# A fused attention and expert block: value bias moved from TensorE to VectorE, hs to ScalarE, and steps reordered

## The chip, the core and the metric

The kernel runs on one core of a Trainium2 chip. The metric is the device time of one execution in microseconds (us), the median over the runs shown; lower is better. The engines named below are TensorE (PE: matmuls and transposes), VectorE (DVE), ScalarE (ACT), GpSimd (POOL) and SyncE (SP, which only issues transfers). Each has a queue of its own and works it off in order; one engine waits for another only through semaphores written out by hand.

## What is computed

A Flamingo-style block over 32 batch items, each with 112 tokens of width 256 and 375 context rows of width 256. Cut to what matters here:

```
n   = layernorm(x)                                   # called xn
qp  = relu(n @ Wq + bq);  kp = relu(ctx @ Wk + bk)
vp  = relu(ctx @ Wv + bv)                            # the value bias bv
lg  = relu(qp @ kp.T) / 16 + mask
x   = x + tanh(g0) * relu(lg @ vp)                   # called x2
hs  = layernorm(x)                                   # hs
Q, K, V = hs @ q_w + q_b, ...                        # 16 heads of 8
ao  = softmax(Q @ K.T / sqrt(8)) @ V
probs = softmax((ao @ o_w + o_b) @ router_w + router_b)
two best of 8 experts for each token, weights normalised
x   = x + tanh(g1) * (hs + 0.3 * sum of the two experts' gelu MLPs)
```

## The kernel before

The program has three parts. The first is a software pipeline over the 32 batch items, written as one function `iteration` per engine. The second handles tiles of 128 tokens sorted by expert, 63 of them. The third adds the results and writes them out. The change lies in the first part alone and in its ends.

In iteration i the engines work on several items at once. `live(k)` guards the steps of item i - k: item i + 1 has its layernorm and its context split into a high and a low part (`ctx_hi`, `ctx_lo`); item i gets keys, values, logits and x2; item i - 1 gets hs and its Q, K, V; item i - 2 its attention; item i - 3 the router logits and the choice of experts; item i - 4 its places in the expert lists and the scatter of its rows to memory. Iterations 6 to 29 are a hardware loop with two iterations in its body, the others are written out. After iteration 31 hand-written code (`last_...`) drains the pipeline.

What sets the order around the change is the order in which each engine's steps are written. TensorE's is: attention scores of item i - 2 (L541, three parts of four matmuls; the third reads `kx_lo`), context keys (L564), transposes of hs (L592) and ao (L599), values (L606 to L609), head transposes (L634), the router's small matmuls (L646 to L651), logits (L670), Q, K, V (L678, L680), head transposes (L634), transpose of xn (L692), output (L701), attention times V (L718), the next query (L524), and a last transpose (L739).

The value bias is a matmul of its own (L606), three for each item. It multiplies a matrix of ones with `bv_r`, which holds the bias in two rows (a rounded part and the rest), and it starts each PSUM accumulation group. `rest_of_setup` makes `bv_r` with five VectorE instructions. ScalarE then reads PSUM and writes `vp` with a relu (L980, L982).

VectorE makes hs (L1338) from x2, the mean `mv2` and `rstd2`, the last of which GpSimd makes (L1612, L1614). VectorE also copies `hsT` out of PSUM (L1223). In each iteration VectorE makes `slots` (L1242 to L1250), the places of the rows to be scattered; then the router's `lg` and `nmx` (L1255, L1257); then the attention logits `lgT` (L1260). GpSimd waits for `slots` before its two scatters (L1599). Behind these in its queue stand the four `kx_lo` instructions (L1608), which the third part of TensorE's scores in the next iteration reads.

ScalarE makes `xn` (L1012) behind the router's exponential `pe_` (L1006).

Of the kernel before, what the change touches and what calls it, by code (L numbers as in the profile page):

```python
# [22 lines left out]
SH = 4  # L23
# [42 lines left out]
def flamingo_block(nc, A, out):  # L66
# [15 lines left out]
    with ExitStack() as ctx:  # L82
# [24 lines left out]
        bv_r = sb("bv_r", [128, D], F32R)  # L107
        one_r = sb("one_r", [128, KP + 1], F32R)
# [53 lines left out]
        nmr = sb("nmr", [S, 2, 1])  # L162
        stats2 = sb("stats2", [S, 2, 6])
# [97 lines left out]
        s_bv = sem("s_bv")  # L261
# [17 lines left out]
        s_vpb = sem("s_vpb")  # L279
        s_vp_a = sem("s_vp_a")  # L280
# [19 lines left out]
        s_rstd2 = sem("s_rstd2")  # L300
        s_hs = sem("s_hs")
# [214 lines left out]
        def _(pe):  # L516
# [11 lines left out]
            def iteration(i, par, live):  # L528
# [41 lines left out]
                if live(0):  # L570
# [8 lines left out]
                    pe.wait_ge(s_vp_b, pos(i))  # L579
# [61 lines left out]
                if live(3) or live(4):  # L641
                    pe.wait_ge(s_vp_b, i + 1)
                if live(4):

                    pe.wait_ge(s_route, route(b(4), R_OH))
                    mm(pa[:, 1, P_EXP:P_EXP + E], tri[:, :], oh[:, u(4), :], start=True, stop=True)  # L646
                    last = mm(pa[:, 1, P_EXP + E:P_EXP + 2 * E], one[:, :], oh[:, u(4), :], start=True, stop=True)
                if live(3):

                    pe.wait_ge(s_aoT_sb, b(3) + 1)  # L650
                    last = mm(pa[0:S, 1, P_RT:P_RT + E], aoT[:, u(3), :], rwf[:, :], start=True, stop=True)  # L651
                if live(3) or live(4):
                    last.then_inc(s_rt, 1)
# [8 lines left out]
                if live(0):  # L662
# [9 lines left out]
                    last.then_inc(s_sc, 1)  # L672
                if live(1):
# [12 lines left out]
                if live(-1):  # L686

                    pe.wait_ge(s_xn, i + 2)
                    if live(0):
                        pe.wait_ge(s_vp_a, i + 1)  # L690
# [141 lines left out]
            pe.wait_ge(s_vp_a, B)  # L832
# [10 lines left out]
            pe.wait_ge(s_vp_b, B)  # L843
# [91 lines left out]
        def _(act):  # L935
            a = nc.scalar.activation
            others = [
                (gates[:], A["gates"], s_gates), (bk[:], A["bk"], s_gates), (bv, A["bv"].partition_broadcast(128), s_gates),
# [8 lines left out]
            def iteration(i, par, live):  # L947
# [12 lines left out]
                if live(-1):  # L960
                    act.wait_ge(s_ctx[u(-1)], 8 * (i + 1 - u(-1)) + 16)
                    act.wait_ge(s_vpb, pos(i))
                    a(ctx_hi[:, u(-1), :, 0:S2], ctx_in[:, u(-1), :, :], ACT.Copy).then_inc(s_ctx_hi, 1)  # L963
                if static and i < 0:
                    act.wait_ge(s_gates, 16 * 3)
                    a(tanh_g[:], gates[:], ACT.Tanh).then_inc(s_tanh, 1)
                if live(0):
# [750 lines left out]
```

## Time and profile before

| | |
|---|---|
| median of 3 runs | 720.65 us (720.0 to 722.1) |
| the profiled execution | 720.33 us |
| its span, first to last instruction | 718.2 us |
| TensorE busy | 652.2 us, 91% of the span |
| VectorE busy | 478.2 us, 67% |
| ScalarE busy | 411.2 us, 57% |
| GpSimd busy | 378.5 us, 53% |
| chain that ended last | PE 90%, DMA 4%, DVE 2%, ACT 1%, POOL 1% |

The span is cut at its first and last instruction, so 2.13 us of the execution lie around it. The first part of the program ends near 500 us; there the chain that ended last leaves TensorE only at the ends of the pipeline. TensorE's matmuls are pipelined: a row of the timeline gives a start and a length that overlaps the next one, so the cost of a matmul is the distance from its start to the next one's.

### The profile page before, as it was taken

How to read it: one execution, taken by the hardware profiler on the slowest of the kernel's cores; microseconds unless marked ns; L12 is line 12 of the kernel's file. 1: busy time of each engine (PE TensorE's matmuls, PEld its weight loads, DVE VectorE, ACT ScalarE, POOL GpSimd, SP SyncE). 2: the span in 40 equal slices, each digit the busy share in tenths (PEclk: the TensorE clock that was granted, in tenths of full speed). 3: DMA queues.
4: the chain of work that ended last, by engine and by line, in shares of the span. 5: the costliest groups of instructions: out<-in, count | busy, mean ns of one | idle time of the engine just before them, and what ended most of it. 6: DMA issues, size and time to landing. Idle time of an engine off the chain costs nothing.

```text
span 718.2 us, 19983 instructions
## 1 busy us (share of the span) xinstructions
PE 652.2 (91%) x5705; PEld 584.0 (81%) x5706; DVE 478.2 (67%) x1551; ACT 411.2 (57%) x1029; POOL 378.5 (53%) x583
## 2 busy tenths in 40 slices
PE   1999999999999999999999999887999999999800
PEld 1889998999899889989998998743899999989700
DVE  5257888888887888888887878784243433333356
ACT  2367777777777767777777777553334444344300
POOL 2356677767676766667676767543133333333300
PEclk9999999999999999999999999999899999999955
DMA  7355611111111121112111110061544444445299
GB/s 187 108 184 189 225 40 46 56 34 41 57 39 34 41 62 34 38 38 62 34 41 44 53 34 21 7 127 51 176 163 165 161 155 158 160 154 166 80 288 325
DMA packets 53955, 73.24 MB, mean 102 GB/s; under 512 B 7588, under 2 KB 33058, under 8 KB 53794
## 3 DMA queue, kind: packets, MB, share of 16 engines
q1 hardware_dynamic: 36274, 46.41, 20.6%
q10 hardware_dynamic: 12576, 15.35, 6.4%
q0 software_dynamic: 5072, 11.08, 4.7%
q8 instruction: 16, 0.26, 0.2%
q14 instruction: 17, 0.14, 0.1%
HBM read 39.43 MB, written 17.78 MB: 80 GB/s over the span
## 4 chain that ended last, share of the span: by engine, by line
PE 90%; DMA 4%; DVE 2%; issue 1%; ACT 1%; ACTq 1%; POOL 1%; SPq 0%; POOLq 0%; DVEq 0%
PE sc L927 15%; PE pa L564 10%; PE pa L914 8%; PE sc L634 6%; PE pm L670 6%; PE pm L701 6%; PE pm L524 5%; PE pm L678 4%; PE pa L718 4%; PE sc L541 4%; DMA pT<-y_d 3%; PE pa L609 3%; PE pa L607 3%; PE pa L608 3%; PE pm L680 2%; PE pa L606 2%
## 5 line engine op out<-in xcount | busy, mean ns | idle before, releaser
L1128 ACT ACTIVATE pT<-pa,b1T 128x128 f32<-128x128 f32 x252 | 72.1, 368 | 106.0 <-PE pa L914 106.0
L1673 POOL DMA_INDIRECT y_d<-vp,kpT x63 | 61.6, 978 | 124.1 <-DVE vp L1522 119.1
L927 PE MATMUL sc<-w,pT 128*128 x504 | 120.5, 383 | 0.2
L927 PEld LDWEIGHTS sc<-w,pT 128*128 128x128 f32 x504 | 91.6, 192 | 11.2 <-issue 0.8
L1517 DVE TENSOR_TENSOR vp<-sc,b 128x256 f32<-128x256 f32 x63 | 26.8, 425 | 97.4 <-PE sc L927 97.4
L1608 POOL TENSOR_SCALAR kx_lo<-k_lo,con 128x112 fp32r<-128x112 f32 x124 | 68.2, 564 | 8.0 <-DVE k_lo L1287 6.9
L914 PEld LDWEIGHTS pa<-pT,w 128*128 128x128 f32 x504 | 67.6, 196 | 4.7 <-issue 0.8
L1599 POOL DMA_INDIRECT rows_d<-row,slots x56 | 55.5, 992 | 29.8 <-issue 24.8
L914 PE MATMUL pa<-pT,w 128*128 128x128 f32 x504 | 68.4, 280 | 1.0 <-DVE pT L1513 0.6
L1207 DVE TENSOR_TENSOR pT<-sc,mx 112x896 f32<-112x896 f32 x60 | 65.5, 1092 | 2.9
L1200 DVE TENSOR_REDUCE mx<-sc 112x8 f32<-112x896 f32 x60 | 64.9, 1082 | 0.5
L1572 POOL TENSOR_TENSOR ctx_lo<-ctx_in,ctx_hi 128x750 fp32r<-128x750 f32 x32 | 53.0, 1658 | 19.0 <-ACT ctx_hi L963 14.0
L634 PE MATMUL sc<-con,pT 112*112 112x112 f32 x480 | 55.9, 259 | 0.0
L609 PE MATMUL pa<-wv_hi,ctx_lo 128*125 128x256 f32 x192 | 54.3, 283 | 0.0
L607 PE MATMUL pa<-wv_hi,ctx_hi 128*125 128x256 f32 x192 | 54.2, 282 | 0.0
L608 PE MATMUL pa<-wv_lo,ctx_hi 128*125 128x256 f32 x192 | 54.0, 281 | 0.0
L670 PE MATMUL pm<-qpT,kpT 128*125 128x112 f32 x384 | 49.3, 278 | 0.8 <-ACT qpT L989 0.8
L634 PEld LDWEIGHTS sc<-con,pT 112*112 112x112 f32 x480 | 49.0, 134 | 0.1
L701 PE MATMUL pm<-vp,lgT 125*112 125x256 f32 x192 | 46.8, 380 | 0.4 <-DVE lgT L1260 0.4
L670 PEld LDWEIGHTS pm<-qpT,kpT 128*125 128x125 f32 x384 | 44.5, 189 | 0.9 <-ACT qpT L989 0.9
L1029 ACT ACTIVATE kx_hi<-k_hi,con 128x112 fp32r<-128x112 f32 x124 | 37.7, 384 | 0.0
L564 PE MATMUL pa<-ctx_hi,wk_hi 128*128 128x376 f32 x128 | 36.3, 365 | 0.5 <-issue 0.5
(273 smaller groups left out, 1636.0 us busy)
## 6 DMA issues: line engine op xcount, KB each, us to landing
w<-w SPq DMA_DIRECT2D x59, 256.0 KB, 2.4
ctx_in<-in_ctx SPq DMA_DIRECT2D x32, 375.0 KB, 3.2
w<-in_w ACTq DMA_DIRECT2D x4, 2048.0 KB, 10.7
kpT<-rows_d SPq DMA_DIRECT2D x63, 65.0 KB, 1.9
xs<-in_x SPq DMA_DIRECT2D x32, 112.0 KB, 2.0
pT<-y_d SPq DMA_DIRECT2D x8, 448.0 KB, 5.9
out<-xb ACTq DMA_DIRECT2D x16, 224.0 KB, 5.7
rows_d<-zrow SPq DMA_DIRECT2D x8, 260.0 KB, 4.4
```

The source lines that it names most:

```text
L564: last = mm(pa[:, m, 0:S2E], w[:, d, m * 128:(m + 1) * 128], x[:, u(0), d, :], start=start and d == 0, stop=stop and d == DC - 1)
L607: mm(o, ctx_hi[:, u(0), d, c * KP:(c + 1) * KP], wv_hi[:, d, :], start=False, stop=False)
L608: mm(o, ctx_hi[:, u(0), d, c * KP:(c + 1) * KP], wv_lo[:, d, :], start=False, stop=False)
L609: return mm(o, ctx_lo[:, u(0), d, c * KP:(c + 1) * KP], wv_hi[:, d, :], start=False, stop=d == DC - 1)
L634: last = nc.tensor.transpose(sc4[0:S, 2 * half_ + h // SH, (h % SH) * S:(h % SH + 1) * S], probs[:, 8 * half_ + h, :], ident[0:S, 0:S])
L670: last = mm(pm[1][0:KP, c * S:(c + 1) * S], kpT[:, u(0), d, c * KP:(c + 1) * KP], qpT[:, u(0), d, :], start=d == 0, stop=d == DC - 1)
L701: last = mm(pm[1][0:S, 0:D], lgT[:, u(0), c, :], vp[:, u(0), c, :], start=c == 0, stop=c == KC - 1)
L914: last = mm(pa[:, v, f * TILE:(f + 1) * TILE], w1s[:, k, f * 128:(f + 1) * 128], xtT[:, v, :], start=True, stop=True)
L927: last = mm(pt[:, v1, 0:D], hT[:, v1, f, :], w2[:, bass.ds(e, 1), f, :].rearrange("p o f -> p (o f)"), start=f == 0, stop=f == FC - 1)
L1128: last = a(hT[:, v, f, :], pa[:, v, f * TILE:(f + 1) * TILE], ACT.Gelu, bias=b1T[:, bass.ds(e, 1), f:f + 1].rearrange("p o f -> p (o f)"))
L1207: return v.tensor_tensor(probs[:, 8 * half_:8 * half_ + 8, :].rearrange("p (g j) t -> p g j t", g=2), sc4[0:S, g, 0:SH * S].rearrange("p g ...
L1608: last = g.tensor_scalar(kx_lo[:, j, :], k_lo[:], con[:, C_SELQ + j:C_SELQ + j + 1], None, ALU.mult)
```

## The change

The three bias matmuls per item go. TensorE's first value matmul now starts the group. VectorE adds the bias as it moves the values from PSUM into `vp`, in two instructions (512 and 256 columns) that signal the new `s_va` and `s_vb`. ScalarE then applies the relu in place on `vp`, behind `pT0`. `bv` gets memory of its own and its setup goes.

hs moves from VectorE to ScalarE. GpSimd makes `nmr2` = -mean * rstd2 behind `rstd2`, and ScalarE makes hs as one activation with that bias and `rstd2` as scale, behind `ctx_hi` and ahead of `kpT`. The copy of `hsT` moves from VectorE to ScalarE.

Four steps change place. VectorE reads the first maximum of the attention scores (`largest(0)`) at the end of an iteration, where hs stood. On VectorE `lgT` comes first, then `lg` and `nmx`, then `slots`. On TensorE the router's matmuls come behind the logits L670. On ScalarE the first exponential comes ahead of `aoT`, and `xn` ahead of `pe_`.

```diff
-                    if d == 0:
-                        mm(o, one_r[:, 0:KP], bv_r[:], start=True, stop=False)
-                    mm(o, ctx_hi[:, u(0), d, c * KP:(c + 1) * KP], wv_hi[:, d, :], start=False, stop=False)
+                    mm(o, ctx_hi[:, u(0), d, c * KP:(c + 1) * KP], wv_hi[:, d, :], start=d == 0, stop=False)
```

On ScalarE:

```diff
+                if live(1):
+                    act.wait_ge(s_nmr2, b(1) + 1)
+                    act.wait_ge(s_base, pos(b(1) - 1))
+                    a(hs[:, u(1), :], x2[:, u(1), :], ACT.Identity, bias=nmr2[:, u(1), :], scale=rstd2[:, u(1), :])\
+                        .then_inc(s_hs, 1)
...
-                    act.wait_ge(s_vpa, i + 1)
-                    a(vp[:, u(0), 0:2, :].rearrange("p c n -> p (c n)"), pa[0:KP, 0, :], ACT.Relu).then_inc(s_vp_a, 1)
-                    act.wait_ge(s_vpb, i + 1)
-                    a(vp[:, u(0), 2, :], pa[0:KP, 1, 0:D], ACT.Relu).then_inc(s_vp_b, 1)
+                if live(1):
+                    act.wait_ge(s_hsT, b(1) + 1)
+                    a(hsT[:, u(1), :, :].rearrange("p c s -> p (c s)"), pm[0][:, 0:DC * S], ACT.Copy).then_inc(s_hsT_sb, 1)
...
+                if live(0):
+                    act.wait_ge(s_va, i + 1)
+                    a(vp[:, u(0), 0:2, :], vp[:, u(0), 0:2, :], ACT.Relu).then_inc(s_vp_a, 1)
+                    act.wait_ge(s_vb, i + 1)
+                    a(vp[:, u(0), 2, :], vp[:, u(0), 2, :], ACT.Relu).then_inc(s_vp_b, 1)
```

On VectorE:

```diff
+                if live(0):
+                    dve.wait_ge(s_vpa, i + 1)
+                    v.tensor_tensor(vp[:, u(0), 0:2, :], pa[0:KP, 0, :].rearrange("p (c n) -> p c n", c=2),
+                                    bv[0:KP, :].unsqueeze(1).broadcast_to([KP, 2, D]), ALU.add).then_inc(s_va, 1)
+                    dve.wait_ge(s_vpb, i + 1)
+                    v.tensor_tensor(vp[:, u(0), 2, :], pa[0:KP, 1, 0:D], bv[0:KP, :], ALU.add).then_inc(s_vb, 1)
...
-                if live(0):
-                    dve.wait_ge(s_rstd2, i + 1)
-                    v.tensor_scalar(hs[:, u(0), :], x2[:, u(0), :], mv2[:, u(0), 0:1], rstd2[:, u(0), :],
-                                    ALU.subtract, ALU.mult).then_inc(s_hs, 1)
+                if live(1):
+                    largest(0, 1)
```

On GpSimd, behind `rstd2`:

```diff
+                    pool.wait_ge(s_rstd2, n0)
+                    g.tensor_scalar(nmr2[:, u(0), :], mv2[:, u(0), 0:1], rstd2[:, u(0), :], -1.0,
+                                    ALU.mult, ALU.mult).then_inc(s_nmr2, 1)
```

VectorE in the loop body, from the end of the attention's second subtraction, before:

```order
L1207 TENSOR_TENSOR pT<-sc,mx 112x896
L1229 ISA
L1230 BN_STATS stats<-xs 112x6
L385 REGISTER_ALU
L1234 BN_AGGR mv<-stats 112x2
L1241 REGISTER_ALU
L1242 TENSOR_TENSOR place<-pa,run 112x8
L1243 TENSOR_TENSOR run<-pa,run 128x8
...
L1250 CAST slots<-slotf 112x2
L1255 TENSOR_TENSOR lg<-pa,rbf 112x8
...
L1257 TENSOR_REDUCE nmx<-lg 112x1
...
L1260 SCALAR_TENSOR_TENSOR lgT<-pm,maskT 125x336
```

And the same place after the change:

```order
L1202 TENSOR_TENSOR pT<-sc,mx 112x896
...
L1221 TENSOR_TENSOR vp<-pa,bv 125x512
L1224 TENSOR_TENSOR vp<-pa,bv 125x256
...
L1227 BN_STATS stats<-xs 112x6
...
L1231 BN_AGGR mv<-stats 112x2
L1236 SCALAR_TENSOR_TENSOR lgT<-pm,maskT 125x336
L1244 TENSOR_TENSOR lg<-pa,rbf 112x8
...
L1246 TENSOR_REDUCE nmx<-lg 112x1
...
L1252 TENSOR_TENSOR place<-pa,run 112x8
L1253 TENSOR_TENSOR run<-pa,run 128x8
...
L1260 CAST slots<-slotf 112x2
```

The two bias additions stand ahead of the statistics of the next item, and `slots`, which was the first of the three small groups, is now the last, behind `lgT`.

ScalarE in the loop body, from the split of the context on, before:

```order
L963 ACTIVATE ctx_hi<-ctx_in 128x2x375
L969 ACTIVATE kpT<-pa,bk 128x375
L971 ACTIVATE kpT<-pa,bk 128x375
```

And after:

```order
L956 ACTIVATE ctx_hi<-ctx_in 128x2x375
...
L960 ACTIVATE hs<-x,nmr,rstd 112x256
...
L967 ACTIVATE kpT<-pa,bk 128x375
L969 ACTIVATE kpT<-pa,bk 128x375
...
L972 ACTIVATE pT<-pT 112x896
L975 ACTIVATE aoT<-pm 128x112
L978 ACTIVATE hsT<-pm 128x224
```

hs now stands ahead of both `kpT` instructions, for whose result TensorE's value matmuls wait.

## Rows read from the trace of the kernel before

**Rows 1.** Windows, third scores part of iteration 4 to that behind iteration 31: us; busy; clock.

```profile
68.92:463.96 395.04, 392.57 (x3970) 357.90 (x3966) 327.78 (x1116) 288.80 (x668) 272.20 (x443) 1.00 0.17 51
```

**Rows 2.** Timeline of TensorE, one iteration: start us, us, engine line op out<-in xcount.

```profile
252.53 0.39 PE L541 MATMUL sc<-kx_lo,q_hi 32*112 32x448 f32 x4
...
255.23 0.36 PE L606 MATMUL pa<-bv_r,one_r 128*125 128x256 f32 x1
...
256.13 0.28 PE L606 MATMUL pa<-bv_r,one_r 128*125 128x256 f32 x1
...
256.96 0.28 PE L606 MATMUL pa<-bv_r,one_r 128*125 128x256 f32 x1
...
258.56 0.17 PE L646 MATMUL pa<-oh,tri 112*128 112x8 bf16 x1
...
258.81 1.54 PE L670 MATMUL pm<-qpT,kpT 128*125 128x112 f32 x12
260.19 0.61 PE L678 MATMUL pm<-hsT,fk 128*128 128x112 f32 x4
...
263.87 0.97 PE L718 MATMUL pa<-pT,vx 112*32 112x112 f32 x32
```

**Rows 3.** Timeline of VectorE in the same iteration; in brackets idle time before, and releaser.

```profile
259.00 0.17 DVE L1242 TENSOR_TENSOR place<-pa,run 112x8 f32<-112x8 f32 x1 [0.21 <-PE pa L651]
...
259.49 0.17 DVE L1250 CAST slots<-slotf 112x2 uint32<-112x2 f32 x1
259.57 0.16 DVE L1255 TENSOR_TENSOR lg<-pa,rbf 112x8 f32<-112x8 f32 x1
259.76 0.16 DVE L1257 TENSOR_REDUCE nmx<-lg 112x1 f32<-112x8 f32 x1
260.39 0.51 DVE L1260 SCALAR_TENSOR_TENSOR lgT<-pm,maskT 125x336 f32<-125x336 f32 x1 [0.47 <-PE pm L670]
260.82 0.15 DVE L1272 TENSOR_REDUCE m<-pe_ 112x1 f32<-112x8 f32 x1
...
262.85 0.38 DVE L1293 COPY xnT<-pa 128x224 f32<-128x224 f32 x1
...
264.99 0.48 DVE L1320 SCALAR_TENSOR_TENSOR x<-att,tanh_g,xs 112x256 f32<-112x256 f32 x1 [0.31 <-ACT att L1034]
```

**Rows 4.** Timeline of GpSimd in the same iteration, from the next item's nmr on.

```profile
259.87 0.27 POOL L1588 TENSOR_SCALAR nmr<-mv,rstd 112x1 f32<-112x1 f32 x1 [0.17 <-POOL rstd L1584]
260.73 1.04 POOL L1599 DMA_INDIRECT rows_d<-row,slots  x1 [0.60 <-issue]
...
263.05 2.19 POOL L1608 TENSOR_SCALAR kx_lo<-k_lo,con 128x112 fp32r<-128x112 f32 x4
266.30 0.19 POOL L1612 TENSOR_TENSOR vare<-mv,eps 112x1 f32<-112x1 f32 x1 [1.07 <-DVE mv L1327]
266.57 0.57 POOL L1614 TENSOR_TENSOR rstd<-vare,half 112x1 f32<-112x1 f32 x1
```

**Rows 5.** Timelines of VectorE and GpSimd where slots came last, iteration 31 and the drain.

```profile
457.35 0.17 DVE L1250 CAST slots<-slotf 112x2 uint32<-112x2 f32 x1
...
458.33 1.03 POOL L1599 DMA_INDIRECT rows_d<-row,slots  x1 [4.92 <-DVE slots L1250]
...
494.10 0.17 DVE L1372 CAST slots<-slotf 112x2 uint32<-112x2 f32 x1
...
494.55 0.94 POOL L1641 DMA_INDIRECT rows_d<-row,slots  x1 [1.27 <-DVE slots L1372]
```

**Rows 6.** Timeline of VectorE in the drain: an addition of 512 columns out of PSUM.

```profile
471.91 0.68 DVE L1432 TENSOR_TENSOR b1r<-pa,b1r 128x512 f32<-128x512 f32 x1
```

**Rows 7.** Groups by line, 0 to 500 us: count, busy us, mean ns, idle before.

```profile
L1012 ACT ACTIVATE xn<-xs,nmr,rstd 112x256 f32<-112x256 f32 x32 | 18.8, 589 | 5.7 <-POOL nmr L1588 5.7
L969 ACT ACTIVATE kpT<-pa,bk 128x375 f32<-128x375 f32 x32 | 18.4, 575 | 26.7 <-PE pa L564 26.7
L1338 DVE TENSOR_SCALAR hs<-x,mv,rstd 112x256 f32<-112x256 f32 x32 | 14.9, 466 | 14.5 <-POOL rstd L1614 14.5
L1223 DVE COPY hsT<-pm 128x224 f32<-128x224 f32 x31 | 11.8, 381 | 0.2 <-PE pm L592 0.2
```

More of the change, by code:

```diff
@@ L106, in flamingo_block @@
         bk = sb("bk", [128, DC])
-        bv_r = sb("bv_r", [128, D], F32R)
-        one_r = sb("one_r", [128, KP + 1], F32R)
+        bv = sb("bv", [128, D])
         maskT = sb("maskT", [KP, KC, S])
@@ L162, in flamingo_block @@
         nmr = sb("nmr", [S, 2, 1])
+        nmr2 = sb("nmr2", [S, 2, 1])
         stats2 = sb("stats2", [S, 2, 6])
@@ L300, in flamingo_block @@
         s_rstd2 = sem("s_rstd2")
+        s_nmr2 = sem("s_nmr2")
         s_hs = sem("s_hs")
@@ L672, in iteration @@
                     last.then_inc(s_sc, 1)
+                if live(3) or live(4):
+                    pe.wait_ge(s_vb, i + 1)
+                if live(4):
+                    pe.wait_ge(s_route, route(b(4), R_OH))
+                    mm(pa[:, 1, P_EXP:P_EXP + E], tri[:, :], oh[:, u(4), :], start=True, stop=True)
+                    last = mm(pa[:, 1, P_EXP + E:P_EXP + 2 * E], one[:, :], oh[:, u(4), :], start=True, stop=True)
+                if live(3):
+                    pe.wait_ge(s_aoT_sb, b(3) + 1)
+                    last = mm(pa[0:S, 1, P_RT:P_RT + E], aoT[:, u(3), :], rwf[:, :], start=True, stop=True)
+                if live(3) or live(4):
+                    last.then_inc(s_rt, 1)
                 if live(1):
@@ L1003, in iteration @@
                         .then_inc(s_pT0, 1)
-                if live(3):
-                    act.wait_ge(s_route, route(b(3), R_NMX))
-                    a(pe_[:, u(3), :], lg[:, u(3), :], ACT.Exp, bias=nmx[:, u(3), :], scale=1.0,
-                      accum_out=zs[:, u(3), :]).then_inc(s_pe, 1)
+                if live(0):
[3 more added lines that the diff above has]
+                    a(vp[:, u(0), 2, :], vp[:, u(0), 2, :], ACT.Relu).then_inc(s_vp_b, 1)
                 if live(-1):
@@ L1013, in iteration @@
                         .then_inc(s_xn, 1)
+                if live(3):
+                    act.wait_ge(s_route, route(b(3), R_NMX))
+                    a(pe_[:, u(3), :], lg[:, u(3), :], ACT.Exp, bias=nmx[:, u(3), :], scale=1.0,
+                      accum_out=zs[:, u(3), :]).then_inc(s_pe, 1)
                 if live(1):
@@ L1079, in folded @@
                 a(w1f[:, e, :], W1F_AT[e], ACT.Copy).then_inc(s_w1f_sb, 1)
+            act.wait_ge(s_nmr2, B)
+            a(hs[:, Z % 2, :], x2[:, Z % 2, :], ACT.Identity, bias=nmr2[:, Z % 2, :], scale=rstd2[:, Z % 2, :]).then_inc(s_hs, 1)
             last_aoT(X)
@@ L1348, in last_softmax @@
                 h = slice(8 * half_, 8 * half_ + 8)
-                dve.wait_ge(s_s, b + 1)
-                v.tensor_reduce(mx[:, b % 2, h], sc4[0:S, g, 0:SH * S].rearrange("p g (j t) -> p g j t", j=SH),
-                                AX.X, ALU.max).then_inc(s_max, 1)
+                if not (b == Y and half_ == 0):
+                    dve.wait_ge(s_s, b + 1)
+                    v.tensor_reduce(mx[:, b % 2, h], sc4[0:S, g, 0:SH * S].rearrange("p g (j t) -> p g j t", j=SH),
+                                    AX.X, ALU.max).then_inc(s_max, 1)
                 dve.wait_ge(s_T1 if half_ else s_T0, b)
```

97 lines of the change are left out of this document (35 added, 62 removed).

## The prediction

> **What bounds the kernel now.** I read the windows first. Between the third scores part of iteration 4 and the one behind iteration 31 lie 395.04 us, in which TensorE is busy 392.57 us at a granted clock of 1.00 of full speed; that is 28 iterations of 14.11 us each [rows 1]. The reader should see that no other engine comes near (327.78 us is the next), and that TensorE's own order of work is the bound. Then I read the timelines of one iteration, engine by engine [rows 2 to 4], to find how far behind TensorE the others run. VectorE waits twice for TensorE in the stretch that matters, 0.21 us ahead of place and 0.47 us ahead of lgT [rows 3]. GpSimd ends kx_lo at 263.05 + 2.19 = 265.24, and TensorE needs it in the third scores part of the next iteration, one iteration of 14.11 us behind 252.53, so at 266.64 [rows 2, 4]: a slack of 1.4 us. The change spends that slack, so the question is what bounds an iteration once TensorE has less to do.
>
> **TensorE's gain.** From one bias matmul to the next are seven matmuls in 256.96 - 256.13 = 0.83 us, 0.12 us each [rows 2]. Three go, 0.36 us per item. If TensorE stays the bound, an iteration takes 14.11 - 0.36 = 13.75 us. The setup of bv_r stands beside TensorE's first keys, and I count its removal at nothing, from 0 to -0.5 us.
>
> **The scatter loop.** I follow the loop through slots, starting at a third scores part (252.53) [rows 2].
> - TensorE reaches the end of the logits L670 at 260.19, 7.66 us later. The router's matmuls (258.81 - 258.56 = 0.25 us) now stand behind them and the bias matmuls (0.36 us) are gone: 7.05 us [rows 2].
> - VectorE starts lgT 0.20 us behind that (260.39 - 260.19) and is free for the next after 0.43 us (260.82 - 260.39). The router's matmuls have finished by then. lg to nmx takes 0.19 us, nmx to place I take as the 0.08 us between two independent small instructions (slots to lg), place to slots 0.49 us, slots itself 0.17 us: 1.56 us in all [rows 2, 3].
> - GpSimd starts the scatter. In the loop it starts 0.60 us behind nmr, with slots long done [rows 4]. How long it takes when slots is last shows twice: 458.33 - 457.52 = 0.81 us at the same line, and 494.55 - 494.27 = 0.28 us in the drain [rows 5]. I take 0.81 us, since it is the same instruction with the same waits, and keep 0.28 us as the other end.
> - Scatters and kx_lo: 263.05 - 260.73 = 2.32 us and 2.19 us, 4.51 us [rows 4]. k_lo is there long before.
>
> The sum is 7.05 + 1.56 + 0.81 + 4.51 = 13.93 us, and with some 0.05 us for the handover to TensorE (an estimate below the 0.20 us of TensorE to VectorE, since no matmul has to drain) 13.98 us. With 0.28 us it is 13.45 us, below TensorE's 13.75 us. So with my value the scatter loop is the longest: TensorE waits about 0.23 us in each iteration, ahead of the third scores part.
>
> **What else moves.** VectorE gets 0.68 us for the 512 columns [rows 6] and about 0.4 us for 256 (an estimate: half the columns, the fixed part kept), and loses hs (0.47 us) and the hsT copy (0.38 us) [rows 7]: net +0.2 us against the 0.68 us that it waits; nothing. It runs late elsewhere: slots ends 8.61 us behind the third part, and the choice of experts starts only with pe_, which waits for nmx (done at 7.05 + 0.63 + 0.19 + 0.16 = 8.03 us) and now stands behind xn (0.59 us [rows 7]); I put its end at 8.85 us, an estimate. From there to the end of the xnT copy took 263.23 - 260.82 = 2.41 us, 0.2 us of it waiting [rows 3]; so xnT is there at about 11.05 us, where TensorE wants it for L718 at 263.87 - 252.53 - 0.36 = 10.98 us [rows 2]. That loop is 13.8 us, hidden under 13.98 us but not under 13.75 us.
>
> ScalarE gets hs (0.59 us, the form of xn) and the hsT copy; the relu out of SBUF I take at the price of the one out of PSUM. It idles far more than that in an iteration (288.80 us busy of 395.04) [rows 1, 7]. GpSimd's nmr2 costs 0.17 + 0.27 = 0.44 us behind rstd2 [rows 4]. Behind kx_lo come vare2 (0.27 us to the next), rstd2 0.57, nmr2 0.44, hs 0.59, kpT 0.58: 2.45 us after the third part kpT's first half is done, and the values want it at 255.23 - 252.53 = 2.70 us [rows 2, 4, 7]. What is queued behind hs on ScalarE is kpT, so this slack of 0.25 us is the thinnest cover of the change.
>
> VectorE's x2 (264.99, 0.48 us) runs while kx_lo does (to 265.24) and is not longer for it [rows 3, 4]. The Trainium skill, page "SBUF — State Buffer", section "Who interferes with whom", says that a VectorE instruction with two inputs in SBUF and a GpSimd instruction that reads SBUF shut each other out for the whole instruction. By that rule x2, which now meets the middle of kx_lo, would start up to 0.55 us late, 0.3 us of it hidden, and the time would be 0 to 3 us above my sum; by the row it costs nothing.
>
> **The sum.** Iterations 0 to 3 have no scatter: 4 x -0.36 = -1.4 us. Then 28 x (13.98 - 14.11) = -3.6 us. At the drain hs comes 0.44 + 0.12 us later through GpSimd and ScalarE, on the path there: +0.5 us. Together -4.5 us. The profiled execution took 720.33 us (span 718.2 and 2.13 around it), the median is 0.3 us above it: 720.65 - 4.5 = 716.1 us.
>
> **The rivals.**
> 1. TensorE stays the bound. The scatter starts as fast as in the drain (0.28 us [rows 5]), or anything up to 0.55 us. The time is then -1.4 - 28 x 0.36 + 0.5 = -11 us: 709.7 us, or 711 us if the xnT loop of 13.8 us holds. For it: in the drain the same kind of instruction was that quick, and in the loop it starts 0.60 us behind nmr [rows 4] with slots long done, so that part of the 0.81 us may be gone over before slots arrives. Against it: the one scatter of this line that waited for slots took 0.81 us. Chance 0.27.
> 2. No gain. The scatter loop has 0.1 to 0.2 us more than my rows show (a handover of 0.20 us as between TensorE and VectorE, a slower start of place). From 14.08 to 14.18 us the gain is gone: 719 to 722 us. Chance 0.17.
> 3. Slower: hs holds up kpT. The loop kx_lo, vare2, rstd2, nmr2, hs, kpT, values, logits, slots, scatter, kx_lo is the scatter loop with 2.45 us in place of TensorE's 2.70 us. If nmr2 starts 0.60 us behind rstd2, as the scatter does behind nmr [rows 4], that is +0.43 us, and two handovers of 0.20 us make +0.83 us, 0.58 us over the cover. It decides from 0.25 us on; from 0.38 us it costs time. At 0.6 us an iteration takes 13.98 + 0.35 = 14.33 us: -1.4 + 6.2 + 0.5, 726 us. For it: TensorE would wait ahead of the values, and each engine in that chain works in order. Against it: nmr, the same form, started 0.17 us behind its rstd. Chance 0.13.
>
> That the change does not do what it says would show in the order of instructions; the matmuls are gone from it, so I give this nothing.
>
> **How the numbers follow.** My case, the scatter loop at 13.9 to 14.05 us (713.5 to 718.3 us), has 0.43. Faster by over 0.3%, which is about what a measurement of this kernel can tell from no change, means below 718.5 us: 0.43 + 0.27 = 0.70. Same is rival 2, 0.17, and slower rival 3, 0.13. The range takes my case, rivals 1 and 2 and the near end of 3: 709 to 723.5 us.
>
> **What would show it.** In the profile after, right steps look so: no bias matmuls, TensorE's values 0.36 us shorter per item; GpSimd's first scatter waits for slots, 0.8 us from the end of slots to its start; TensorE idles about 0.2 us per iteration ahead of the third scores part, released by kx_lo; steady iterations near 14.0 us. Rival 1 shows TensorE without idle time and iterations of 13.75 us. Rival 3 shows TensorE waiting for kpT ahead of the values. Wrong would be a wait that none of these names: xnT ahead of L718, vp ahead of L701, or hsT ahead of the Q and K matmuls.

## The result, and the profile after

The changed kernel took 724.03 us (median of 20 runs, 719.86 to 726.31), the kernel before 720.56 us (20 runs, 718.87 to 722.81). The ratio is 1.0042, with a 95% interval of 1.0027 to 1.0057: slower by 0.4%, where 716.1 us was predicted, with a range up to 723.5 us. The profiled execution took 723.97 us, with a span of 721.7 us, 3.5 us more than the 718.2 us of before. Cut at the same three marks, the two spans differ like this:

| stretch, us | before | after | difference |
|---|---|---|---|
| start to the third scores part of iteration 4 | 68.92 | 68.68 | -0.24 |
| from there to the one behind iteration 31 | 395.04 | 394.81 | -0.23 |
| from there to the first tile's matmul (the drain) | 37.74 | 40.84 | +3.10 |
| the rest (tile phase and end) | 216.50 | 217.37 | +0.87 |

The three bias matmuls per item are gone, and yet 28 iterations take what they took. First the windows of the changed kernel for the second stretch, in the columns of [rows 1]:

```profile
68.68:463.49 394.81, 388.77 (x3886) 347.52 (x3879) 338.51 (x1118) 311.13 (x724) 279.66 (x473) 1.00 0.17 51
```

TensorE is busy 3.8 us less than in [rows 1], and the stretch is 0.23 us shorter. The waits of the changed kernel, 68 to 463 us (engine line waited for: us in total, times, longest us), name what TensorE waits for instead:

```profile
POOL rows_d L1595 <- DVE slots L1260: 51.0, 28, 5.7
...
PEld sc L539 <- POOL kx_lo L1604: 12.5, 27, 0.8
```

Both rows are new. One iteration of the changed kernel follows, TensorE's timeline first, then VectorE's and GpSimd's; they answer to [rows 2 to 4].

```profile
252.22 0.46 PE L539 MATMUL sc<-kx_lo,q_hi 32*112 32x448 f32 x4 [0.16 <-POOL kx_lo L1604]
...
257.98 1.47 PE L650 MATMUL pm<-qpT,kpT 128*125 128x112 f32 x12
259.29 0.17 PE L658 MATMUL pa<-oh,tri 112*128 112x8 bf16 x1
...
266.31 0.47 PE L539 MATMUL sc<-kx_lo,q_hi 32*112 32x448 f32 x4
```

```profile
257.00 0.68 DVE L1221 TENSOR_TENSOR vp<-pa,bv 125x512 f32<-125x512 f32 x1
257.59 0.41 DVE L1224 TENSOR_TENSOR vp<-pa,bv 125x256 f32<-125x256 f32 x1
...
259.49 0.51 DVE L1236 SCALAR_TENSOR_TENSOR lgT<-pm,maskT 125x336 f32<-125x336 f32 x1 [0.86 <-PE pm L650]
...
260.18 0.17 DVE L1252 TENSOR_TENSOR place<-pa,run 112x8 f32<-112x8 f32 x1
...
260.68 0.17 DVE L1260 CAST slots<-slotf 112x2 uint32<-112x2 f32 x1
...
262.65 0.38 DVE L1290 COPY xnT<-pa 128x224 f32<-128x224 f32 x1
...
264.82 0.47 DVE L1317 SCALAR_TENSOR_TENSOR x<-att,tanh_g,xs 112x256 f32<-112x256 f32 x1
```

```profile
261.65 1.04 POOL L1595 DMA_INDIRECT rows_d<-row,slots  x1 [1.68 <-DVE slots L1260]
263.00 0.94 POOL L1595 DMA_INDIRECT rows_d<-row,slots  x1 [0.31 <-issue]
263.98 2.28 POOL L1604 TENSOR_SCALAR kx_lo<-k_lo,con 128x112 fp32r<-128x112 f32 x4
```

This is the scatter loop of the prediction, link by link: 7.07 us from the third part to the end of the logits (259.29 - 252.22), 1.56 us on VectorE up to the end of slots, 0.80 us until the scatter starts (261.65 - 260.85), 2.33 us to the start of kx_lo, 2.28 us of kx_lo, 0.05 us to the next third part. Together 14.09 us, and so the iterations stand, nearly one like the other, where before they alternated between some 14.05 and 14.24 us.

The drain holds the rest. TensorE's timeline of the changed kernel behind iteration 31, then the windows (columns as in [rows 1]) of the changed kernel:

```profile
463.49 0.46 PE L750 MATMUL sc<-kx_lo,q_hi 32*112 32x448 f32 x4 [0.51 <-POOL kx_lo L1604]
465.45 0.60 PE L821 MATMUL pm<-con,hs 112*128 112x112 f32 x2 [1.50 <-ACT hs L1083]
466.17 3.64 PE L806 MATMUL pa<-w,obf_b 128*32 128x512 f32 x16
469.75 1.20 PE L832 MATMUL pm<-hsT,fk 128*128 128x112 f32 x4
...
499.52 1.04 PE L882 MATMUL sc<-con,b1r 128*128 128x128 f32 x8
...
504.33 0.30 PE L914 MATMUL pm<-con,kpT 128*128 128x128 f32 x1 [3.25 <-DMA kpT<-rows_d]
```

```profile
464.00:466.00 2.00, 0.55 (x3) 0.47 (x3) 1.89 (x2) 0.60 (x1) 1.57 (x5) 0.71 0.00 0
466.00:468.00 2.00, 2.00 (x14) 0.52 (x16) 1.90 (x4) 1.10 (x2) 1.07 (x2) 0.50 0.05 8
468.00:470.00 2.00, 2.00 (x13) 0.34 (x6) 0.79 (x1) 0.00 (x0) 0.00 (x0) 0.50 0.00 0
470.00:472.00 2.00, 2.00 (x12) 2.00 (x13) 0.00 (x0) 0.00 (x0) 0.00 (x0) 0.59 0.00 0
```

The same stretches of TensorE in the kernel before:

```profile
465.64 0.38 PE L828 MATMUL pm<-con,hs 112*128 112x112 f32 x2 [1.30 <-DVE hs L1338]
466.05 1.92 PE L813 MATMUL pa<-w,obf_b 128*32 128x512 f32 x16
...
496.93 1.04 PE L889 MATMUL sc<-con,b1r 128*128 128x128 f32 x8
...
501.70 0.30 PE L921 MATMUL pm<-con,kpT 128*128 128x128 f32 x1 [3.21 <-DMA kpT<-rows_d]
```

From the last item's hs to b1r TensorE took 31.29 us before and 34.07 us after. The granted clock is 0.50 (the lower level, 1.2 GHz) there, so the same 16 matmuls of the first bias fold take 3.64 us instead of 1.92 us. In the three waits ahead of that TensorE did nothing for 0.60 us (avT), 0.51 us (kx_lo) and 1.50 us (hs); before there were two, of 0.60 and 1.30 us. A mean of 0.71 between 464 and 466 us and 0.50 behind it put the fall near 464.84 us, inside the wait for hs (463.95 to 465.45). From b1r to the first tile the two kernels take the same, 4.77 and 4.81 us.

The mean granted clock of each run hints at how often this happens. Of the changed kernel's 20 runs, 7 had a mean of 0.970 or more and took 719.86 to 721.48 us; the other 13 had 0.965 to 0.969 and took 722.60 to 726.31 us. So the runs of the first group are no faster than the kernel before, and those of the second cost some 4 us more. The stretch that the profile shows accounts for 2.8 us of such a difference; what else the slower runs hold, no profile of them shows.

### The profile page after: what moved, and what is told of

It reads as the page before. It is cut to its first block, busy times and chain, and to the rows that moved or that the text cites. A ratio compares the mean times of both kernels' runs of the same rounds, so it can differ in the third digit from the quotient of the medians.

```text
span 721.7 us, 19921 instructions
## 1 busy us (share of the span) xinstructions
PE 651.1 (90%) x5609; PEld 573.0 (79%) x5610; DVE 486.7 (67%) x1547; ACT 436.2 (60%) x1092; POOL 386.9 (54%) x615
## 4 chain that ended last, share of the span: by engine, by line
PE 73%; POOL 11%; issue 5%; DVE 4%; DMA 4%; ACT 1%; ACTq 1%; SPq 0%; POOLq 0%; DVEq 0%
PE sc L920 16%; PE pa L562 10%; PE pa L907 8%; PE pm L650 6%; POOL kx_lo L1604 5%; PE sc L627 5%; POOL rows_d L1595 4%; DMA pT<-y_d 3%; PE pa L603 3%; PE pa L604 3%; PE pa L605 3%; PE sc L539 3%; PE pm L694 3%; PE pm L522 2%; PE pm L671 2%
## 5 line engine op out<-in xcount | busy, mean ns | idle before, releaser
L1604 POOL TENSOR_SCALAR kx_lo<-k_lo,con 128x112 fp32r<-128x112 f32 x124 | 70.2, 579 | 7.7 <-DVE k_lo L1284 6.6
L603 PE MATMUL pa<-wv_hi,ctx_hi 128*125 128x256 f32 x192 | 57.1, 297 | 0.0
L650 PE MATMUL pm<-qpT,kpT 128*125 128x112 f32 x384 | 47.3, 273 | 0.8 <-ACT qpT L985 0.8
L985 ACT ACTIVATE qpT<-pm,bq 128x112 f32 (+1 forms) x64 | 19.2, 351 | 29.2 <-PE pm L522 29.2
```

The costliest lines, as they stand in the source:

```text
L650: last = mm(pm[1][0:KP, c * S:(c + 1) * S], kpT[:, u(0), d, c * KP:(c + 1) * KP], qpT[:, u(0), d, :], start=d == 0, stop=d == DC - 1)
L1604: last = g.tensor_scalar(kx_lo[:, j, :], k_lo[:], con[:, C_SELQ + j:C_SELQ + j + 1], None, ALU.mult)
```

## The experiments

Ratios are against the kernel before on the same chip, whose median was 722.24 us beside the first four kernels, 721.33 us beside the next four and 722.26 us beside the last four. "Loop" is the mean iteration from the third scores part of iteration 4 to that behind iteration 31, "drain" the time from there to the first tile's matmul, "to b1r" the part of the drain up to b1r, "end" the rest; these four come from the one profiled run of each kernel.

| kernel | ratio | loop | drain | to b1r | end | runs with mean clock of 0.970 or more |
|---|---|---|---|---|---|---|
| before | 1 | 14.11 | 37.74 | 32.97 | 216.50 | 50 of 69 |
| changed | 1.0042 | 14.10 | 40.84 | 36.03 | 217.37 | 7 of 20 |
| old_order | 1.0050 | 14.09 | 39.57 | 33.44 | 218.1 | 1 of 6 |
| fold_first | 0.9982 | 14.10 | 38.03 | 32.05 | 220.6 | 10 of 12 |
| before_fold_first | 1.0003 | 14.11 | 38.83 | 32.95 | 216.4 | 8 of 12 |
| both | 0.9991 | 14.08 | 38.21 | 32.10 | 218.0 | 8 of 12 |
| last_hs_dve | 1.0000 | 14.10 | 37.93 | 32.65 | 217.3 | 8 of 12 |
| pad | 1.0041 | 14.11 | 39.40 | 33.12 | 218.1 | 3 of 12 |
| router_mid | 0.9901 | 13.77 | 40.99 | 35.06 | 217.7 | 0 of 5 |
| mid_fold | 0.9861 | 13.77 | 37.95 | 32.02 | 217.9 | 3 of 4 |
| before_late_hs | 1.0021 | 14.11 | 40.90 | 34.95 | 217.6 | 2 of 12 |
| bias_alone | 1.0301 | 14.83 | 38.92 | 32.98 | 218.4 | 3 of 4 |
| mid_hs_dve | 1.0076 | 14.29 | 38.98 | 32.99 | 218.9 | 5 of 6 |
| kxlo_first | 1.0348 | 14.95 | 42.70 | 36.48 | 218.2 | 2 of 4 |

The row of the kernel before counts the 69 runs that stood beside these experiments. A mean of 0.970 is only the mark that parts the changed kernel's runs in two. It counts low stretches anywhere, also those of the tile phase and the end that every profile has: the profiled run of last_hs_dve has 0.969 with a drain at 1.00. Some runs lie below the mark in every kernel, and the two kernels with shorter loops lie lower for the same low stretches, since their span is shorter.

The drains differ in one thing more than hs and the clock. From b1r to the first tile, whose rows TensorE awaits there, it is 4.77 and 4.81 us in the profiles of before and changed, and 5.28 to 6.28 us in all the others. What sets this was not traced; it is why kernels are compared below up to b1r.

**1. VectorE's old order (old_order).** In the changed kernel's VectorE program, lg and nmx (live(3)) and then lgT come behind slots:

```diff
-                if live(0):
-                    dve.wait_ge(s_sc, i + 1)
-                    v.scalar_tensor_tensor(out=lgT[:, u(0), :, :]...
-                if live(3):
-                    ...
                 if live(4):
                     ...
                     v.tensor_copy(slots[:, w4, :], slotf[:, w4, :]).then_inc(s_slots, 1)
+                if live(3):
+                    ...
+                if live(0):
+                    dve.wait_ge(s_sc, i + 1)
+                    v.scalar_tensor_tensor(out=lgT[:, u(0), :, :]...
```

> The changed kernel with one part undone: VectorE makes place and slots, then lg and nmx, then lgT, in the order of the kernel before. Theory (the scatter loop: in the profile after the change TensorE's third scores part waits for kx_lo, which stands behind the scatters, which wait for slots, 14.09 us per iteration): slots ends about 0.45 us earlier, the loop falls to some 13.65 us and TensorE or the xnT copy bounds an iteration at 13.75 to 13.9 us; over 28 iterations 5 to 9 us less, and TensorE's waits for kx_lo are gone: 715 to 719 us. Rival (the iterations are long because GpSimd's and VectorE's instructions shut each other out at SBUF, kx_lo 2.28 us in place of 2.19 us): the order of slots changes nothing, iterations stay at 14.1 us and the time near 724 us. The drain's 3 us loss stays in both.

Measured: 725.85 us (722.25 to 726.46), ratio 1.0050 (1.0033 to 1.0067). The 715 to 719 us of the theory were missed. The wait for kx_lo is gone, but the iterations are not at 13.75 us: they alternate between 14.03 and 14.23 us. The waits of this kernel, 68 to 463 us:

```profile
DVE place L1239 <- PE pa L663: 32.0, 28, 1.6
...
PE pa L711 <- DVE xnT L1290: 5.6, 26, 0.4
...
PEld sc L539 <- POOL kx_lo L1604: 0.3, 1, 0.3
```

VectorE now stands 1.14 us in each iteration ahead of place, because the router's matmuls come behind the logits; slots, lg, nmx, lgT, the choice of experts and xnT all follow late, and TensorE waits for xnT ahead of L711 instead. So two loops had nearly the same length, and taking one away uncovered the other.

**2. The drain: work for TensorE ahead of the last hs (fold_first, before_fold_first, both).** The first moves one block in the changed kernel's drain, the second does the same in the kernel before, the third is the first with VectorE's old order:

```diff
             last_scores(Y)
+            pe.wait_ge(s_va, B)
+            pe.wait_ge(s_avT_sb, X + 1)
+            pe.wait_ge(s_experts, 16 * 6)
+            bias_fold(0, pa[:, 0, :])
             pe.wait_ge(s_qpT, B)
...
             last_aoT(X)
-            pe.wait_ge(s_va, B)
-            pe.wait_ge(s_avT_sb, X + 1)
-            pe.wait_ge(s_experts, 16 * 6)
-            bias_fold(0, pa[:, 0, :])
```

> The changed kernel, in whose drain TensorE does the first bias fold (16 matmuls) ahead of the transposes of the last hs, so that it has work while it would wait 1.5 us for hs. Theory (that idle time lowers the granted clock of TensorE from 2.4 to 1.2 GHz for some 6 us, so that the fold takes 3.64 us in place of 1.92 and the Q, K, V matmuls 2.3 in place of 1.4): the clock stays at 1.00 in the drain, and the time falls by 3 to 4 us to 720 to 721 us; the spread of the runs falls too. Rival (the drain is longer because the last hs comes later through GpSimd and ScalarE): only the wait is filled, 0.5 to 1.5 us less, 723 us.

> The kernel before with the same move in the drain. Its clock stays at 1.00 there in the profile. Theory (clock): only the 1.3 us wait is filled, so 0.5 to 1.3 us less than before, 719.5 to 720 us; about a third of what the move gives in the changed kernel. Rival (the move helps by its order alone): the same gain as in the changed kernel.

> The changed kernel with both edits: VectorE's old order of slots, lg, nmx, lgT, and the first bias fold ahead of hs in the drain. Theory (both losses are separate and are named rightly): the two gains add, 711 to 715 us, faster than the kernel before by about 1%. Rival (the gain of the first edit is lost in the next loop, through xnT or hs and kpT): 718 us or more.

Measured: 721.47 us (718.53 to 724.69), ratio 0.9982 (0.9968 to 0.9996); for the kernel before with the move 721.97 us, 1.0003 (0.9992 to 1.0014); both 720.86 us, 0.9991 (0.9975 to 1.0006). The move takes 0.6% off the changed kernel and nothing off the kernel before, where 0.5 to 1.3 us were expected, and the runs of the former with a mean clock of 0.970 or more go from 7 of 20 to 10 of 12. That speaks for the idle time as a cause of the low clock. TensorE's timeline of the kernel before with the move, then of the changed kernel with it, shows why the former gained nothing:

```profile
467.16 0.70 PE L839 MATMUL pm<-hsT,fk 128*128 128x112 f32 x4 [1.42 <-DVE hsT L1436]
```

```profile
467.03 0.70 PE L832 MATMUL pm<-hsT,fk 128*128 128x112 f32 x4 [0.41 <-DVE hsT L1432]
```

In the kernel before the fold fills the wait for hs, and TensorE then stands 1.42 us for the copy of hsT, which the fold had covered; it reaches b1r after 32.95 us in place of 32.97. In the changed kernel it stands 0.41 us there and needs 32.05 us, 1.07 us less than pad below, the same kernel without the move in a run that kept its clock. So of what the move gives the changed kernel about 1.1 us are filled time, and only the rest is the clock. With both edits the time is that of the fold alone: the rival of that run, that VectorE's old order gives nothing by itself, was right.

**3. The last hs alone (last_hs_dve), and its mirror (before_late_hs).** The first gives only the last item's hs back to VectorE, the second makes the opposite edit in the kernel before. The edit of the first:

```diff
-            act.wait_ge(s_nmr2, B)
-            a(hs[:, Z % 2, :], x2[:, Z % 2, :], ACT.Identity, bias=nmr2[:, Z % 2, :], scale=rstd2[:, Z % 2, :]).then_inc(s_hs, 1)
...
+                if static and i == B - 1:
+                    dve.wait_ge(s_rstd2, B)
+                    v.tensor_scalar(hs[:, u(0), :], x2[:, u(0), :], mv2[:, u(0), 0:1], rstd2[:, u(0), :],
+                                    ALU.subtract, ALU.mult).then_inc(s_hs, 1)
```

> The changed kernel, with the hs of the last item alone made by VectorE straight behind rstd2, as in the kernel before. Theory (the drain): in the changed kernel hs came later through GpSimd and ScalarE, TensorE idled 1.50 us for it instead of 1.30 us, and at about that point its granted clock fell to 0.50 for 6.83 us. With the old path TensorE idles about 1.3 us there; if the longer idle time is what brought the clock down, the rows of the drain show 1.00 again, the first tile starts some 2 to 3 us earlier than the changed kernel's 504.33, and the time is 1 to 3 us less. Rival (the clock falls by chance of when the drain begins, whatever the length of this one idle time): the clock falls in this run too, and the time is within 1 us of the changed kernel's 724.0 us.

> The kernel before, with the hs of the last item alone made as the changed kernel does (nmr2 by GpSimd, then ScalarE). It is the mirror of the kernel that gave the last hs back to VectorE, which took 720.6 us beside 724.5 us of the changed kernel's twin and had a mean granted clock of 0.970 or more in 8 of 12 runs, against 3 of 12 of that twin. Theory (the drain): TensorE's idle time for the last hs grows from 1.30 us to about 1.8 us, most runs have a second stretch at the lower clock and a mean granted clock under 0.970, and the time is 2 to 4 us above the kernel before. Rival (the clock in the drain does not hang on this idle time): the same share of runs as in the kernel before is at 0.970 or more, and the time is within 1 us of it.

Measured: 720.56 us (719.22 to 726.56) and ratio 1.0000 (0.9983 to 1.0017) for the first, 3.9 us below the twin of the changed kernel in the same comparison (pad, 724.50 us); 723.54 us (720.53 to 724.59) and 1.0021 (1.0006 to 1.0035) for the mirror, 1.3 us above the kernel before. TensorE's timeline of the first, then of the mirror, then the mirror's windows:

```profile
462.17 0.46 PE L750 MATMUL sc<-kx_lo,q_hi 32*112 32x448 f32 x4 [0.51 <-POOL kx_lo L1606]
463.51 0.38 PE L821 MATMUL pm<-con,hs 112*128 112x112 f32 x2 [0.88 <-DVE hs L1333]
463.92 1.92 PE L806 MATMUL pa<-w,obf_b 128*32 128x512 f32 x16
```

```profile
465.69 0.38 PE L830 MATMUL pm<-con,hs 112*128 112x112 f32 x2 [1.80 <-ACT hs L1084]
465.91 0.26 PE L795 MATMUL pm<-con,ao 112*128 112x112 f32 x1
466.10 3.02 PE L815 MATMUL pa<-w,obf_b 128*32 128x512 f32 x16
```

```profile
466.00:468.00 2.00, 2.00 (x14) 0.50 (x16) 1.90 (x4) 1.10 (x2) 1.30 (x2) 0.70 0.04 8
468.00:470.00 2.00, 2.00 (x12) 0.95 (x5) 0.78 (x1) 0.00 (x0) 0.00 (x0) 0.50 0.02 4
```

One instruction of 0.6 us, moved once in 720 us, changes how many runs keep a mean of 0.970, and it does so in both kernels. The size missed in the mirror: 1.3 us in place of 2 to 4, though only 2 of its 12 runs kept a mean of 0.970. Its profiled low stretch is also shorter than the changed kernel's: 3.02 us against 3.64 us for the same 16 matmuls, and 34.95 us to b1r against 36.03 us.

**4. Addresses (pad).** The changed kernel's buffers behind bv lie 496 to 504 bytes lower than before; this one puts them back.

```diff
         bv = sb("bv", [128, D])
+        pad = sb("pad", [128, KP + 1])
...
-        nmr2 = sb("nmr2", [S, 2, 1])
...
         ones8 = sb("ones8", [128, E])
+        nmr2 = sb("nmr2", [S, 2, 1])
```

> The changed kernel, with an unused SBUF buffer of 504 bytes behind bv and nmr2 as the last buffer, so that every buffer behind bv lies at the address that it has in the kernel before (in the changed kernel they lie 504 and 496 bytes lower). Theory (addresses): the tile phase, which lasted 217.4 to 220.6 us in the profiles with the changed buffers and 216.4 to 216.5 us in those with the old ones, is slower through these addresses; then it takes 216.5 us here, and the time is 1 to 3 us less than the changed kernel's 724.0 us. Rival (chance or the time at which the tiles begin): the tile phase varies as before and the time is within 1 us of 724 us.

Measured: 724.50 us (721.96 to 726.04), ratio 1.0041 (1.0027 to 1.0054), an end of 218.1 us. The addresses make no difference that shows, and the theory falls. Its profiled run kept the clock in the drain after the same 1.50 us without work, although most of its runs lost it: the idle time makes the fall likely, not certain.

**5. The router's matmuls inside the logits (router_mid, mid_fold).** router_mid has VectorE's old order, and the router's matmuls with their waits, made a function router(), stand behind the first third of the logits:

```diff
                     for c in range(KC):
                         for d in range(DC):
                             last = mm(pm[1][0:KP, c * S:(c + 1) * S], kpT[:, u(0), d, c * KP:(c + 1) * KP],
                                       qpT[:, u(0), d, :], start=d == 0, stop=d == DC - 1)
+                        if c == 0:
+                            router()
                     last.then_inc(s_sc, 1)
-                if live(3) or live(4):
-                    pe.wait_ge(s_vb, i + 1)
...
-                if live(3) or live(4):
-                    last.then_inc(s_rt, 1)
```

mid_fold also has the block of the second experiment ahead of the last hs.

> The changed kernel with VectorE's old order (place and slots, then lg, nmx, lgT) and with the router's matmuls put behind the first third of the logits rather than behind all of them. Theory: two loops of nearly the same length held the iterations, the one through slots, scatter and kx_lo in the changed kernel (14.09 us), and, with the old order alone, the one through router's matmuls, place, slots, lg, nmx, lgT, the choice of experts and xnT (VectorE waited 1.1 us of each iteration for the router's matmuls behind the logits, and TensorE 0.2 us for xnT ahead of L711). With the router's results there 0.9 us sooner both are over 0.5 us shorter, TensorE is the bound, and an iteration takes 13.75 us and 0.1 us for the loop's back edge: 28 x -0.25 = -7 us against the changed kernel up to the drain, and a time of 715 to 719 us (the tile phase may give a part of it back). Rival: some further loop (hs and kpT, or vp by VectorE ahead of the router) is just as long, iterations stay at 14.0 us or more, and the time is 722 us or more.

> As the kernel with the router's matmuls behind the first third of the logits and VectorE's old order, and in the drain the first bias fold ahead of the transposes of the last hs, so that TensorE has work while it waits. If the loop theory and the drain theory both hold, up to the first tile it is 8 to 11 us ahead of the changed kernel, and the time is 713 to 717 us, faster than the kernel before. If the tile phase is bound by something that does not start earlier when the tiles do, it gives most of this back: 718 to 721 us with the first tile at 494 to 496.

Measured: 714.22 us (714.16 to 715.01), ratio 0.9901 (0.9888 to 0.9914), and 712.16 us (710.46 to 712.44), ratio 0.9861 (0.9845 to 0.9877). Both are below the range that was expected of them. VectorE's and GpSimd's timelines of router_mid, one iteration (third parts at 247.41 and 261.29):

```profile
253.95 0.17 DVE L1244 TENSOR_TENSOR place<-pa,run 112x8 f32<-112x8 f32 x1 [0.23 <-PE pa L653]
...
254.91 0.51 DVE L1262 SCALAR_TENSOR_TENSOR lgT<-pm,maskT 125x336 f32<-125x336 f32 x1
...
259.53 0.51 DVE L1322 SCALAR_TENSOR_TENSOR x<-att,tanh_g,xs 112x256 f32<-112x256 f32 x1 [0.20 <-ACT att L1040]
```

```profile
255.68 1.04 POOL L1600 DMA_INDIRECT rows_d<-row,slots  x1 [0.60 <-issue]
257.03 0.94 POOL L1600 DMA_INDIRECT rows_d<-row,slots  x1 [0.31 <-issue]
258.00 2.46 POOL L1609 TENSOR_SCALAR kx_lo<-k_lo,con 128x112 fp32r<-128x112 f32 x4
```

slots is done ahead of the scatter again (it starts 0.60 us behind nmr, as in [rows 4]), TensorE waits neither for kx_lo nor for xnT, and the iterations are 13.7 and 13.9 us in turn: of the 0.36 us of the bias matmuls 0.34 us arrive. Both loops had to go for either to count. In the drain of router_mid the low clock returned (3.37 us for the 16 matmuls); mid_fold has work there instead, reaches b1r after 32.02 us in place of 35.06, and is the fastest kernel of this study. Its first tile:

```profile
492.60 0.45 PE L919 MATMUL pm<-con,kpT 128*128 128x128 f32 x1 [4.36 <-DMA kpT<-rows_d]
```

**6. One part alone, and two other placements (bias_alone, mid_hs_dve, kxlo_first).** bias_alone is the kernel before with the bias matmuls replaced by VectorE's two additions and the relu out of SBUF, and nothing else of the change. mid_hs_dve is router_mid with every hs back on VectorE:

```diff
-                    a(hs[:, u(1), :], x2[:, u(1), :], ACT.Identity, bias=nmr2[:, u(1), :], scale=rstd2[:, u(1), :])\
-                        .then_inc(s_hs, 1)
...
+                    v.tensor_scalar(hs[:, u(0), :], x2[:, u(0), :], mv2[:, u(0), 0:1], rstd2[:, u(0), :],
+                                    ALU.subtract, ALU.mult).then_inc(s_hs, 1)
```

kxlo_first is the changed kernel with GpSimd's kx_lo ahead of its two scatters.

> The kernel before with the value bias alone moved: no bias matmuls, VectorE adds bv behind its second subtract, ScalarE takes the relu out of SBUF; router's matmuls stay ahead of the logits, VectorE and GpSimd keep hs and the hsT copy. Theory: the router's matmuls overwrite the bank that VectorE must first have read. VectorE ends its second subtract at 258.1 where the router's matmuls would start at 258.2; with 1.0 us for the two adds and 0.2 us of handover TensorE waits 1.1 us in each iteration. An iteration takes 13.75 + 1.1 = 14.85 us, 28 x 0.74 = 21 us more than before: about 742 us. Rival (the bias move alone is harmless and the other moves of the change are what costs): 721 us or less.

> The kernel with the router's matmuls behind the first third of the logits and VectorE's old order (714.2 us), with hs of every item back on VectorE and without nmr2; the hsT copy stays on ScalarE. If hs on ScalarE is what lets VectorE keep up with the adds: VectorE waits for rstd2 and makes hs, its chain up to the second add comes 0.6 us later, TensorE waits 0.1 to 0.4 us for the router's bank, an iteration takes 13.9 to 14.15 us, and the time is 717 to 724 us. If hs is neutral, as my prediction counted it: iterations of 13.77 us and 714 us or less, since the last hs comes sooner too.

> The changed kernel with GpSimd's kx_lo ahead of the two scatters. Theory: kx_lo no longer waits for slots and TensorE not for kx_lo, so that the loop through the scatters, as the changed kernel has it, is gone. But vare2, rstd2, nmr2 and hs now stand behind the scatters: kx_lo ends at about 264.8, the scatters at 267.6, hs is there 2.85 us later on, and kpT, queued behind hs on ScalarE, 4.4 us behind the third scores part where the values want it at 2.7 us. TensorE waits 1 to 1.7 us ahead of the values, an iteration takes 14.8 to 15.5 us, and the time is 744 to 762 us. If the scatters do not hold GpSimd as long as that: 13.75 to 14 us and 713 to 721 us.

Measured: bias_alone 743.96 us, ratio 1.0301 (1.0277 to 1.0324), iterations of 14.83 us (14.85 expected). mid_hs_dve 728.53 us (725.39 to 729.20), 1.0076 (1.0054 to 1.0099), iterations of 14.29 us, longer than the 13.9 to 14.15 us expected, and the time is above the 717 to 724 us too (the row below shows half a microsecond per item; where the last 0.15 us comes from was not traced). kxlo_first 748.46 us, 1.0348 (1.0319 to 1.0378), iterations of 14.95 us. The waits of the three, each for its own iterations:

```profile
PE pa L637 <- DVE vp L1216: 25.0, 28, 1.0
```

```profile
DVE hs L1333 <- POOL rstd L1612: 13.7, 28, 0.5
```

```profile
ACT hs L960 <- POOL nmr L1614: 48.7, 28, 2.5
...
PE pm L590 <- ACT hs L960: 19.3, 27, 1.1
```

The value bias alone costs 3%: TensorE waits 0.9 us per item for the bank that VectorE has not yet read, so the other moves of the change are what makes it affordable. hs on ScalarE is one of them: with hs on VectorE, VectorE waits 0.5 us per item for rstd2, spends 0.47 us on hs, and the gain of 0.34 us turns into a loss of 0.18 us per iteration. And kx_lo can't go ahead of the scatters, since vare2, rstd2, nmr2 and hs then come late.

## Why the prediction was wrong, step by step

- **TensorE's gain of 0.36 us per item**: right. router_mid shows 0.34 us of it, 14.11 to 13.77 us.
- **Iterations 0 to 3, -1.4 us**: wrong. Nothing was gained: the 0.24 us of the first stretch are there already at TensorE's first matmul (13.85 against 14.09 us), and from it to the third part of iteration 4 both kernels take 54.83 us. There is no scatter yet, but there is hs, for which TensorE waits on ScalarE twice, here and for 0.18 us at 43.95 us:

```profile
31.32 0.38 PE L590 MATMUL pm<-con,hs 112*128 112x112 f32 x2 [0.65 <-ACT hs L960]
```

TensorE waits for hs itself, ahead of its transposes, which the sum had no term for; behind that its weight loads wait 0.2 us for kpT ahead of the values in both iterations, so the 0.25 us of cover that the prediction called the thinnest were not there either. The two waits for hs are 0.83 us of the 1.4 us; the rest was not traced.
- **The scatter loop**: this is the step that failed first. The mechanism is right in every link, and rival 1 is out, since the scatter starts 0.80 us behind slots (0.81 expected). The term was mis-sized: 14.09 us in place of 13.98. TensorE's link is 0.02 us longer, and kx_lo takes 2.28 us in place of 2.19. 0.11 us times 28 is 3.1 us, most of the 3.6 us that the sum expected; rival 2, no gain, begins at 14.08 us and is what the loop did, though not for its reason: the handover took 0.05 us and not 0.20, and VectorE's link was the 1.56 us of the sum.
- **x2 beside kx_lo costs nothing**: wrong, and this is the larger part of that 0.11 us. The row of before had x2 starting 1.94 us behind kx_lo, near its end. The prediction asked only whether x2 would be late; the loss fell on kx_lo, which lies in the loop. The four kx_lo instructions of the iteration shown above (shortest, median and longest in ns):

```profile
L1604 POOL TENSOR_SCALAR kx_lo<-k_lo,con x4: 552/566/641, 264.0 to 265.7; 128x112 fp32r<-128x112 f32 x4
```

The longest is the second, into which x2 falls. In nearly all iterations kx_lo takes 2.19 us with x2 starting 1.9 us or more behind it (before), 2.28 us with 0.84 us (changed), 2.24 us with 1.30 us (old_order), 2.46 us with 1.53 us (router_mid), but again 2.19 us with 1.67 us (bias_alone), where x2 itself is longer, 0.59 us. VectorE pays elsewhere too: its small instruction row beside kx_lo took 0.42 us in the changed kernel and 0.22 us before. No run moved x2 alone, so the price by place is read from kernels that differ in more. The Trainium skill, page "SBUF — State Buffer", section "Who interferes with whom", puts such a pair of instructions one behind the other for the whole instruction; the traces have the sign of it, but 0.05 to 0.27 us in place of x2's whole 0.48 us in the three kernels where kx_lo grew, with x2 itself at 0.47 to 0.51 us there.
- **The xnT loop of 13.8 us, hidden**: right for the changed kernel, where TensorE never waits for xnT. VectorE's old order uncovered it, at 14.1 us.
- **Rival 3, hs holds up kpT**: absent from the steady iterations of the changed kernel, and seen at 0.2 us in two of the first. In kxlo_first hs is late in all of them, but TensorE waits for hs itself, 19.3 us in all, ahead of its transposes (L590).
- **The drain, +0.5 us**: wrong. hs came 0.28 us later behind the third part (1.96 against 1.68 us), well within the term, but the clock fell, which no step of the prediction had: +2.8 us from hs to b1r in the profiled run. This is the step that took the time out of the range. The median is above the kernel before for this reason as far as the mean clock can tell: the runs at 0.970 or more stand within 1 us of 720.56 us.
- **The rest, 0 expected**: +0.87 us. It was 216.4 and 216.5 us in two profiles, of before_fold_first and before, and 217.3 to 220.6 us in all the others, those with the old loop too (217.6 us for before_late_hs, 218.4 us for bias_alone). pad has the addresses of before and 218.1 us. What sets it stays open; its spread is larger than its difference.

Against the prediction of -4.5 us, the profiled span has: +3.4 us from the loop (-3.6 expected, -0.2 found), +1.2 us from the first iterations, +2.6 us from the drain and +0.9 us from the rest, together 8.0 us, so -4.5 became +3.5.

## What to carry to other kernels

A loop that is within 0.1 us of the one it replaces gives nothing back: add up every loop that closes through the moved steps with the durations that they will have at their new places, and shorten all that lie within the gain before counting it. Where two results leave one group of matmuls (the router's here), put the group where the one that starts the longest chain needs it, in the middle of another group if need be. And at a drain, ask what TensorE has to do while it waits: a block of independent matmuls put ahead of the wait was worth 0.6% in the changed kernel, and nothing in the kernel before, where the next wait, for hsT, took its place.

## What was not expected of the hardware

- TensorE's granted clock fell from 1.00 to 0.50 in the drain, and how often seems to hang on what TensorE did while the last hs was made. Of the six profiles with a last wait of 1.50 us or more, four show the fall (changed 1.50, before_late_hs 1.80, router_mid 1.85, kxlo_first 3.38) and two do not (pad 1.50, old_order 1.91). Of the eight with 1.31 us or less, or with a bias fold in its place, none does. By the mean clock, the first six kernels kept 0.970 or more in 15 of 59 runs and the kernel before, at 1.30 us, in 50 of 69; last_hs_dve (0.88 us), fold_first and both in 26 of 36, before_fold_first, with its 1.42 us one step later, in 8 of 12. The stretch cost 1.1 to 1.7 us in the one group of 16 matmuls of 1.92 us alone. So the idle time makes the fall likely and does not settle it.
- Four GpSimd instructions of 2.19 us took up to 0.27 us more with a VectorE instruction of two inputs beside them, by where within them it fell as far as the kernels can be compared; of the 0.27 us in router_mid, 0.23 us lie on the fourth, into which x2 falls there.
- The loop's back edge, 0.16 to 0.21 us of "issue" ahead of every second first scores part, vanished from the iteration time where TensorE waits for something else anyway: from iteration 7 to 30 the changed kernel's are 14.07 to 14.13 us.
